# First attention layer of a two-layer graph kernel: destination terms as f32 on 40 partitions instead of three bf16 parts on 120

**Profile.** The page is one execution under the profiler, slowest core; times in us unless marked ns, Lnnn a source line. Parts: engine busy times, 40 slices in busy tenths (PEclk is TensorE's granted clock), DMA queues, the critical chain, the costliest instruction groups (busy, mean ns, idle before and its releaser), DMA issues.

```text
span 2120.2 us, 37295 instructions
## 1 busy us (share of the span) xinstructions
PE 1478.3 (70%) x8315; PEld 1356.5 (64%) x8315; DVE 1413.9 (67%) x4403; ACT 525.7 (25%) x1452; POOL 1573.9 (74%) x1669
## 2 busy tenths in 40 slices
PE   7554444444444444444479999999999999999997
PEld 6544444344444444444378888888888888888886
DVE  5775666666666666666666776776776777777676
ACT  3122222222222222222221222222222222222222
POOL 7777777777777777777567777777777777777775
PEclk8555555555555555555555555555555555555555
DMA  7433333333333333333255556565555555555553
GB/s 168 94 80 76 77 76 74 80 75 73 81 75 73 81 76 72 82 74 74 54 157 150 147 152 152 147 152 148 149 153 147 150 151 148 151 148 152 146 153 93
DMA packets 234066, 241.70 MB, mean 114 GB/s; under 512 B 101087, under 2 KB 206847, under 8 KB 234015
## 3 DMA queue, kind: packets, MB, share of 16 engines
q0 software_dynamic: 66560, 126.07, 26.0%
q1 hardware_dynamic: 154130, 103.22, 19.4%
q10 hardware_dynamic: 13325, 11.89, 1.8%
HBM read 227.04 MB, written 13.96 MB: 114 GB/s over the span
## 4 chain that ended last, share of the span: by engine, by line
POOL 29%; issue 11%; DVE 5%; DMA 3%; PE 2%; DVEq 0%; POOLq 0%; ACT 0%; ACTq 0%
POOL room_t L1145 29%; DMA room_t<-T,idx 3%; DVE got L1279 1%; PE bank L1234 1%; DVE got L1275 1%; DVE msg L1311 1%; DVE sc_a L1282 1%; PE bank L1244 0%; DVE hot L1296 0%; PE bank L1220 0%; POOLq L1142 0%; DVE hot_t L1293 0%; DVE acc L1307 0%; DVE y L1341 0%; POOLq L1143 0%
## 5 line engine op out<-in xcount | busy, mean ns | idle before, releaser
L1145 POOL DMA_INDIRECT room_t<-T,idx x832 | 786.6, 945 | 274.8 <-issue 248.3
L760 POOL DMA_INDIRECT got<-T,idx x800 | 754.9, 944 | 243.8 <-issue 238.9
L875 PE MATMUL bank<-hot,msg 128*100 128x40 f32 x1664 | 323.1, 370 | 478.8 <-DVE msg L1002 478.8
L875 PEld LDWEIGHTS bank<-hot,msg 128*100 128x100 f32 x1664 | 293.2, 282 | 494.8 <-DVE msg L1002 494.8
L1234 PE MATMUL bank<-w_e,attr_t 97*128 97x96 f32 x1664 | 413.9, 430 | 13.2 <-DVE got L1279 10.3
L1234 PEld LDWEIGHTS bank<-w_e,attr_t 97*128 97x128 f32 x1664 | 375.0, 330 | 30.6 <-issue 30.0
L1244 PE MATMUL bank<-hot,msg 128*104 128x40 f32 x1664 | 325.1, 371 | 37.7 <-DVE msg L1311 34.0
L1244 PEld LDWEIGHTS bank<-hot,msg 128*104 128x104 f32 x1664 | 307.7, 290 | 64.3 <-DVE msg L1311 63.5
L1275 DVE TENSOR_TENSOR got<-room_t,bank 128x384 f32<-128x384 f32 x208 | 114.7, 552 | 228.0 <-DMA room_t<-T,idx 227.0
L1220 PE MATMUL bank<-cst,room_e 128*96 128x128 f32 x832 | 221.9, 422 | 6.1 <-ACTq L1172 4.3
L1178 ACT ACTIVATE bank<-sc_c 128x32 f32<-128x32 f32 x208 | 41.8, 201 | 687.4 <-DVE sc_c L1286 633.8
(11 more groups left out here) (165 smaller groups left out, 1735.6 us busy)
## 6 DMA issues: line engine op xcount, KB each, us to landing
dst_b<-REL SPq DMA_DIRECT2D x416, 120.0 KB
room_e<-in_edge_attr_dram SPq DMA_DIRECT2D x208, 192.0 KB
room_t<-T,idx POOLq DMA_INDIRECT x832
got<-T,idx POOLq DMA_INDIRECT x800, 2.5
win<-QT SPq DMA_DIRECT2D x208, 22.5 KB
T<-kv ACTq DMA_DIRECT2D x25, 168.0 KB
win<-DT SPq DMA_DIRECT2D x208, 1.9 KB
QT<-q_t ACTq DMA_DIRECT2D x25, 126.0 KB
```

The source lines that it names most:

```text
L760: pool.indirect_dma_start(got[:, g % RING, j, :], None, d.T0, bass.IndirectOffsetOnAxis(ap=s.idx[:, g, j:j + 1], axis=0)).then_inc(gathere ...
L875: ins = pe.matmul(ps_acc[0:ACC0, 0:WIN], msg[:, n % PAR, j, :], hot[:, n % HOTS, j, :], start=(j == 0), stop=(j == QUAD - 1))
L1145: pool.indirect_dma_start(got[:, g % RING, j, :], None, d.T1, bass.IndirectOffsetOnAxis(ap=s.idx[:, g, j:j + 1], axis=0)).then_inc(gathere ...
```

**Timings so far.**

| | us |
|---|---|
| median of three runs | 2122.59 (2122.05 to 2122.95) |
| the profiled execution | 2122.03 |
| its span in the trace | 2120.2 |
| busy: GpSimd / TensorE / VectorE / ScalarE | 1573.9 / 1478.3 / 1413.9 / 525.7 |
| granted TensorE clock, mean | 0.511 of full speed |

**Task.**

```
h = (x @ W).reshape(N, 4, 24)
a_src, a_dst = (h * att_src).sum(-1), (h * att_dst).sum(-1)
e = leaky_relu(a_src[src] + a_dst[dst], 0.2)
e = exp(e - m[dst])                  # m: a maximum per destination
out = segment_sum(e[..., None] * h[src], dst) / segment_sum(e, dst)
z = x + out.reshape(N, 96) @ proj_W.T + proj_b
x = layernorm(x + layernorm(z) * ln_g + ln_b)
# second layer: scores from q[dst], k[src] and projected edge features, exp, sums by dst, layernorm
```

**Modification.** The table DT holds each node's 8 terms once, in f32, instead of as three bf16 rows. The four VectorE instructions that split the terms are gone, and with them a cut of the store into two halves. Per group the loads bring 40 rows and 40 copies of the offsets instead of 120, the one-hot matrix `hot_t` of the first layer is f32 on 40 partitions in a tile of its own, and the product at L865 becomes f32 (40 partitions, 128 columns, 8 terms) instead of bf16 on 120 partitions. The second layer is as before.

```diff
         part // 3,
+        part,
...
-        sp.dma_start(d.DT[3 * z.N:3 * z.NPAD, :].rearrange("(n c) e -> n (c e)", c=3),
-                     zero_rows[:, 0:6 * H0]).then_inc(s.par_more, 16)
+        sp.dma_start(d.DT[z.N:z.NPAD, :], zero_rows[:, 0:4 * H0].bitcast(F32)).then_inc(s.par_more, 16)
...
-    dst_b, hot, hot_t = s.dst_b, s.hot, s.hot_t
+    dst_b, hot = s.dst_b, s.hot
+    hot_t = sb("hot_t", [WIN, PAR, GE])
...
-    win = sb("win", [K3, FEED, 2 * H0], BF16)
+    win = sb("win", [WIN, FEED, 2 * H0])
...
-        sp.wait_ge(split_done, 3)
-        for a, b in zip(cuts[:-1], cuts[1:]):
-            for q0, q1 in bands(NP):
-                sp.dma_start(d.DT[3 * CW * a:3 * CW * b, :].rearrange("(w q h c) e -> q w (h c e)", q=NP, h=HALF, c=3)[q0:q1],
-                             d_tab[q0:q1, HALF * a:HALF * b, :, :].rearrange("q (w h) c e -> q w (h c e)", h=HALF)
-                             ).then_inc(d_stored, 16)
+        sp.wait_ge(prep, 3)
+        for q0, q1 in bands(NP):
+            sp.dma_start(window_rows(d.DT, 0, z.NW)[q0:q1],
+                         ad_c[q0:q1, :, :].rearrange("q (w h) e -> q w (h e)", h=HALF)).then_inc(d_stored, 16)
...
-                sp.reg_load(regs, s.base3_row[0:1, turn_of(it)])
-            sp.reg_add(regs[k], regs[k], sp.snap(p * K3))
-            at = sp.snap(regs[k], min_val=0, max_val=3 * z.NPAD - K3)
+                sp.reg_load(regs, s.base_row[0:1, turn_of(it)])
+            sp.reg_add(regs[k], regs[k], sp.snap(p * WIN))
+            at = sp.snap(regs[k], min_val=0, max_val=z.NPAD - WIN)
             sp.wait_ge(dst_done, base + (k + 1))
-            sp.dma_start(dst_b[:, k % FEED, :], d.REL[bass.ds(it * RING + k, 1), :].to_broadcast([K3, GE])
+            sp.dma_start(dst_b[0:WIN, k % FEED, :], d.REL[bass.ds(it * RING + k, 1), :].to_broadcast([WIN, GE])
                          ).then_inc(dst_in[k % FEED], 16)
-            sp.dma_start(win[:, k % FEED, :], d.DT[bass.ds(at, K3), :]).then_inc(dst_in[k % FEED], 16)
+            sp.dma_start(win[:, k % FEED, :], d.DT[bass.ds(at, WIN), :]).then_inc(dst_in[k % FEED], 16)
...
         dve.wait_ge(prep, 3)
-        dve.tensor_copy(d_tab[:, :, 0, :], ad_c[:, :, :]).then_inc(split_done, 1)
-        dve.wait_ge(split_done, 1)
-        dve.tensor_tensor(rest[:, :, :], ad_c[:, :, :], d_tab[:, :, 0, :], ALU.subtract).then_inc(mid_a, 1)
-        dve.wait_ge(mid_a, 1)
-        dve.tensor_copy(d_tab[:, :, 1, :], rest[:, :, :]).then_inc(split_done, 1)
-        dve.wait_ge(split_done, 2)
-        dve.tensor_tensor(d_tab[:, :, 2, :], rest[:, :, :], d_tab[:, :, 1, :], ALU.subtract).then_inc(split_done, 1)
...
-        dve.tensor_copy(ps_c[:, WIN:WIN + 1], s.wcol[:, :]).then_inc(pass_set, 1)
+        dve.tensor_copy(ps_c[:, WIN:WIN + 1], s.pcol[:, :]).then_inc(pass_set, 1)
...
-                dve.wait_ge(mid_a, base + (k + 2))
+                dve.wait_ge(mid_a, base + (k + 1))
...
-                dve.tensor_tensor(hot_t[:, n % PAR, :], dst_b[:, n % FEED, :], ps_c[0:K3, WIN:WIN + 1].to_broadcast([K3, GE]),
+                dve.tensor_tensor(hot_t[:, n % PAR, :], dst_b[0:WIN, n % FEED, :], ps_c[0:WIN, WIN:WIN + 1].to_broadcast([WIN, GE]),
                                   ALU.is_equal).then_inc(hot_t_done, 1)
...
-    d.DT = nc.dram_tensor("DT", [3 * z.NPAD, 2 * H0], BF16).ap()
+    d.DT = nc.dram_tensor("DT", [z.NPAD, 2 * H0], F32).ap()
```

More of the change, by code:

```diff
@@ L690, in edge_phase0 @@
     ad_c = sb("ad_c", [NP, z.NBK, 2 * H0])
-    rest = sb("rest", [NP, z.NBK, 2 * H0])
     part = sb("part", [NP, z.NBK, 2 * H0])
@@ L696, in edge_phase0 @@
     own = sb("own", [NP, HALF, ACC0])
-    d_tab = sb("d_tab", [NP, z.NBK, 3, 2 * H0], BF16)
     ps_acc, ps_t, ps_c, ps_exp = s.bank[0], s.bank[1], s.bank[5], s.bank[6]
@@ L720, in edge_phase0 @@
     q_t = sb("q_t", [NP, HALF, 3, D], BF16)
-    prep, split_done, d_stored, own_exp, own_done, own_turned, own_in = (
-        sem("prep"), sem("split_done"), sem("d_stored"), sem("own_exp"), sem("own_done"), sem("own_turned"), sem("own_in"))
+    prep, d_stored, own_exp, own_done, own_turned, own_in = (
+        sem("prep"), sem("d_stored"), sem("own_exp"), sem("own_done"), sem("own_turned"), sem("own_in"))
     pass_set = sem("pass_set")
@@ L765, in sync @@
         regs = [sp.alloc_register(f"row_at0_{k}") for k in range(RING)]
-        cuts = sorted({0, z.NW // 2, z.NW})
         sp.sem_inc(dst_done, FEED)
-        sp.wait_ge(split_done, 3)
-        for a, b in zip(cuts[:-1], cuts[1:]):
-            for q0, q1 in bands(NP):
-                sp.dma_start(d.DT[3 * CW * a:3 * CW * b, :].rearrange("(w q h c) e -> q w (h c e)", q=NP, h=HALF, c=3)[q0:q1],
-                             d_tab[q0:q1, HALF * a:HALF * b, :, :].rearrange("q (w h) c e -> q w (h c e)", h=HALF)
-                             ).then_inc(d_stored, 16)
+        sp.wait_ge(prep, 3)
+        for q0, q1 in bands(NP):
+            sp.dma_start(window_rows(d.DT, 0, z.NW)[q0:q1],
+                         ad_c[q0:q1, :, :].rearrange("q (w h) e -> q w (h e)", h=HALF)).then_inc(d_stored, 16)
         sp.wait_ge(s.prep, 8)
@@ L777, in sync @@
         sp.wait_ge(s.par_more, 16 * 13)
-        sp.wait_ge(d_stored, 16 * (len(cuts) - 1) * len(bands(NP)))
+        sp.wait_ge(d_stored, STORED)
         def slot(k, it, p, base, rounds, has):
             if k == 0:
-                sp.reg_load(regs, s.base3_row[0:1, turn_of(it)])
-            sp.reg_add(regs[k], regs[k], sp.snap(p * K3))
-            at = sp.snap(regs[k], min_val=0, max_val=3 * z.NPAD - K3)
+                sp.reg_load(regs, s.base_row[0:1, turn_of(it)])
+            sp.reg_add(regs[k], regs[k], sp.snap(p * WIN))
+            at = sp.snap(regs[k], min_val=0, max_val=z.NPAD - WIN)
             sp.wait_ge(dst_done, base + (k + 1))
-            sp.dma_start(dst_b[:, k % FEED, :], d.REL[bass.ds(it * RING + k, 1), :].to_broadcast([K3, GE])
+            sp.dma_start(dst_b[0:WIN, k % FEED, :], d.REL[bass.ds(it * RING + k, 1), :].to_broadcast([WIN, GE])
                          ).then_inc(dst_in[k % FEED], 16)
-            sp.dma_start(win[:, k % FEED, :], d.DT[bass.ds(at, K3), :]).then_inc(dst_in[k % FEED], 16)
+            sp.dma_start(win[:, k % FEED, :], d.DT[bass.ds(at, WIN), :]).then_inc(dst_in[k % FEED], 16)
         turns(sp, z, s, 0, 0, slot, nothing, nothing)
@@ L1368, in build @@
         s.cst = sb("cst", [P, where[-1][1]])
-        s.ident, s.iota, s.wcol, s.heads, s.sel0, s.sel1, s.node_no, s.ones = (s.cst[:, a:b] for a, b in where)
+        s.ident, s.iota, s.wcol, s.pcol, s.heads, s.sel0, s.sel1, s.node_no, s.ones = (s.cst[:, a:b] for a, b in where)
         s.x_sb = sb("x_sb", [NP, z.NBK, D])
```

**Predicted.** GpSimd's gathers were taken to set the pace; nine slower opening groups (5 to 8 us), less some 2 us of earlier start and 3.9 us of slack, shift the end 0 to 2 us: 2123.5 us, between 2120 and 2132.

**After the run.** Run time stayed within half a per cent, up by 0.34%.

The changed kernel took 2129.78 us (median of 13 runs, 2126.34 to 2138.44) against 2122.59 us before (13 runs): a ratio of 1.0034, with a 95% interval of 1.0023 to 1.0044. It is slower by some 7 us. The runs of before lie within about 1 us of each other but for one, those of the changed kernel spread over 5 us and more. Single executions some 8 us over the others are on record for the kernel before too (2130.11 here); none of those was traced.

The account below looks back on a forecast made before the run.

Parts of the forecast that it names:

- the forecast shift of 0 to 2 us: GpSimd, in the opening: its gathers were to move 0 to 2 us later, once, and the end with them.
- the one slower way with a price (2148 us): Between node steps: f32 products make TensorE and VectorE wait, 8 groups over 40 us; slower by over 0.2%: 0.24.
- the pace: GpSimd: gathers of 1.25 us, 5.0 us a group, set the time; savings on loads and VectorE only lengthen VectorE's wait.
- the steady state: TensorE: message sum and product need 3.1 to 3.4 us a group, under 5.0; 13 us of 40 left for nodes.
- the price of nine groups: Opening, TensorE: nine groups at 0.6 to 0.9 us more each put group 8's messages 5 to 8 us later.
- the start of the opening: VectorE: without the split, the first comparison, at 57.08 before, may start some 2 us earlier.
- The sum: Opening: 5 to 8 us later messages, an earlier start and the slack were taken together as 0 to 2 us.
- The slack: Before group 16's gather: it comes at 86.3, group 8's messages are ready at 82.4, so 3.9 us to spare.

**Why the prediction was right in its mechanism and too small in its size.**

**The main cause.** The f32 destination product, which brings each edge the terms of its destination, takes TensorE 1.87 us a group instead of 0.29 us. GpSimd fetches rows into a ring of eight slots, one a group. The rows of the first eight groups are made in the preparation and those of group 8 are the first to be fetched, so nothing waits for gathers there, and the first nine groups run as fast as TensorE and VectorE let them: where no work on finished nodes stands between them, their products start 3.29 us apart, where the message sums of before started 2.41 us apart. The messages of group 8 come too late for GpSimd, which needs that group's slot for group 16; GpSimd stalls once, by 8.4 us in a trace of the changed kernel whose ring started on time, and since it sets the pace of both edge stages, the end moves with it. In the traces the gather of group 16 starts at 86.22 us before, at 94.93 us in the changed kernel, at 87.10 us with the product alone put back to bf16, and at 92.14 us with longer products in the opening alone. With the product alone put back to bf16, and the rest of the change kept, the kernel took 2123.75 us (1.0005 of before). With products of 1.89 us put only into groups 0 to 16 of the kernel before, it took 2128.72 us (1.0033), as the change does (1.0034). With the same products only from group 17 on it took 2123.03 us (0.9999).

**The forecast.** It was 2123.5 us, with 0.72 on a time within 0.2% of before; the time came 0.34% slower, to which 0.24 was given. The 2129.78 us lie between the stated 2120 and 2132, but that is luck: the forecast shift of 0 to 2 us reaches only 2124.6 us, the one slower way with a price (2148 us) was another one, and no step of the prediction gives 2132.

**Right: the pace.** It was said that gathers of 1.25 us set the time and that savings in loads and on VectorE would only lengthen a wait. All queues together moved 224.43 MB instead of 241.70, and nothing came of it: with the smaller loads and without the split, but the product in bf16, the kernel took 2123.75 us, not less than before.

**Right: the steady state holds.** It was said that the longer product fits into the 5.0 us that four gathers take. In the stretch from 300 to 900 us TensorE's busy time rose from 274.7 to 480.5 us, and GpSimd issued 481 gathers, as before; over the whole first edge stage VectorE's wait for gathered rows fell from 202.3 to 149.3 us. The strongest way to a slower time that was named, eight groups with their node work taking longer than the 40 us of their gathers, did not come.

**Right: the price of nine groups.** The product was put at 1.5 to 1.8 us and the nine groups at 5 to 8 us more. The first comparison is the VectorE instruction that makes the one-hot matrix of group 0. From VectorE's first comparison to the end of group 8's messages the kernel before took 25.4 us (57.08 to 82.44), the changed kernel 33.1 us (61.04 to 94.14): 7.7 us more, near the upper bound, as the product was a little over its own (1.87 us).

**Wrong: the start of the opening.** It was said that without the split of the terms the first comparison might start 2 us earlier, which would offset part of this. It cannot. VectorE enters the stage only when ScalarE has made the exponentials of the nodes' own terms, and ScalarE makes them after the last product of the preparation. In the trace of the changed kernel whose ring started on time that step ends at 59.86 and the comparison starts at 61.04; before, at 55.91 and 57.08. It is 1.2 us in both, and the split, which VectorE had ended by 44 us, was never on that path. The start came not 2 us earlier but 4 us later in this trace. TensorE's last products of the preparation show where that came from (start us, duration us; two lines from before, then two from the changed kernel):

```profile
45.41 1.87 PE L377 MATMUL bank<-w_x,x_t 96*128 96x100 f32 x8
49.75 1.03 PE L377 MATMUL bank<-w_x,x_t 96*128 96x100 f32 x8
...
52.67 1.87 PE L377 MATMUL bank<-w_x,x_t 96*128 96x100 f32 x8
55.01 1.03 PE L377 MATMUL bank<-w_x,x_t 96*128 96x100 f32 x8
```

Eight of them take 1.87 us under a granted clock of 0.50 (1.2 GHz) and 1.03 us under 1.00 (2.4 GHz). The clock was at 1.00 from 49 us on before and from 55 us on in the changed kernel; the first of these products started 1.6 us later (41.77 against 40.22), the last ended 3.95 us later. The kernels that were only given more products had their first comparison at 58.05 to 60.19 us, and the changed kernel in another trace, the longest of its 13 executions, at 67.71, with a late ring. Whether the change itself moves the start, or only executions differ, is open: with the product back in bf16 it was at 60.85.

**The sum.** The slack was put at 3.9 us. Before, group 8's messages are ready at 82.44 us and the gather that needs their slot starts 3.8 us later:

```profile
86.22 0.94 POOL L760 DMA_INDIRECT got<-T,idx  x1 [0.30 <-issue]
```

But wherever GpSimd had to wait for these messages, its gather started 0.8 us after they were ready (94.14 to 94.93; 0.78 to 0.79 us in all five traces with such a wait). The prediction had no such term, so only 3.0 us could be used. It took 5 to 8 us, less 2 us, less the slack, as 0 to 2 us; without the 2 us that did not exist its own terms reach 4.1 us, and with the missing 0.8 us 4.9 us. In the trace of the changed kernel the gather of group 16 starts 8.7 us later than before: 7.7 us for the nine groups, 4.0 us of a later start and the 0.8 us, less 3.8 us. With the start of before, 4.7 us would be left, an estimate. The 7.2 us measured lie between the two.

With bf16 products in the opening the slack takes up most of a start that varies: with starts at 60.19 and 60.85 us, 3.1 and 3.8 us later than in the trace before, group 16's gather waited 0.7 and 0.95 us more than usual. With f32 products the slack is used up already, so each such microsecond is paid. That would explain why the times of the changed kernel spread over 5 us, and those with longer products in groups 0 to 16 alone as well (2126.11 to 2131.01 us but for one), where those with longer products from group 17 on lie within 1.4 us; it is argued from single traces and not shown.

**What to carry to other kernels.**

Where one engine sets the pace of a long stage, look at the first reuse of its buffers by itself: until the ring has filled, the other engines run at their own speed, and work that is free in the steady state delays the pacing engine once, for good. Take the start of that opening from what the waiting engine waits for last, not from the step that the change shortens, and count the time from a release to the start of what it releases. And work added for an experiment must be measured before it counts as a dose.

**What was not expected of the hardware.**

Fewer rows made the product hardly cheaper: in bf16 it took 0.26 us in its place on 40 partitions and 0.29 us on 120. A bf16 weight load of 128 columns took 101 ns (median) on 40 partitions and 107 ns on 120; in f32 on 40 partitions it took 330 ns, and there were two to a product. The median lines of the product (min/median/max ns), first the changed kernel, then its bf16 variant:

```profile
L861 PEld LDWEIGHTS bank<-win,hot_t x1664: 282/330/335, 69.0 to 1060.0; 40*128 40x128 f32 x185
```

```profile
L863 PEld LDWEIGHTS bank<-win,hot_t x832: 99/101/113, 62.2 to 1042.2; 40*128 40x128 bf16 x167
```

The Trainium skill, page "TensorE: Matmul & The Clock Gate", section "LDWEIGHTS (loading the stationary operand)", says that a weight load is timed by its columns and not by the contraction rows; the two bf16 medians agree to 6 ns. Its section "Weight-path perf modes — Fast Weight Load (FWL) and DoubleRow" says that the fast load works with 128 columns and not for FP32; the step from 101 to 330 ns goes the same way, though no run here shows whether the fast load was at work.

Products issued back to back cost far less than one in its place in the loop: 4 took 0.29 us, 20 took 0.71 us and 64 took 1.89 us, so 27 ns for each of the last 44.

In the preparation, groups of eight f32 products (L310) took 1.85 us until 17 us and then 1.02 us in the trace before, and 1.85 us until 37 us in the longest execution of the changed kernel, under a granted clock of 1.00 in both; the granted clock does not show this step. That execution started its ring 5.7 us late. In the edge stages the granted clock was 0.50, the lower level (1.2 GHz), in both kernels, with TensorE busy for 46% or for 80% of the stretch from 300 to 900 us.
